# Writing out the looped blocks and attention steps of a product-key expert layer

## What was changed

`schedule` issues all 16 blocks of a pass as Python steps with integer block numbers, and `attention` all its steps, so that no engine has a loop, a jump back, or a semaphore count or address in a register. The work, its order on each engine and every wait keep their values.

```diff
         def schedule(eng, phase, body):
 
             base = phase * NB
-            first = min(2, NB) if NB >= 6 else NB
-            for n in range(-2, first):
+            for n in range(-2, NB):
                 body(base, base + n, n >= 0, 0 <= n + 1 < NB, n + 2 < NB, (base + n) % 2)
-            if first < NB:
-                with eng.Fori(first // 2, NB // 2 - 1) as pair_no:
-                    n = eng.snap(pair_no * 2 + base)
-                    body(base, n, True, True, True, 0)
-                    body(base, n + 1, True, True, True, 1)
-                body(base, base + NB - 2, True, True, False, 0)
-                body(base, base + NB - 1, True, False, False, 1)
...
-            first = 2 if NB >= 8 else NB + 2
-            for i in range(first):
+            for i in range(NB + 2):
                 one(i)
-            if first == 2:
-                pairs = (NB - 5) // 2
-                with eng.Fori(1, pairs + 1) as row:
-                    i = eng.snap(row * 2)
-                    body(i, 0, lambda j: True)
-                    body(i + 1, 1, lambda j: True)
-                for i in range(2 * pairs + 2, NB + 2):
-                    one(i)
```

## The program it belongs to

```python
x = x + 0.5 * ffn(layernorm(x))
x = x + attn(layernorm(x))
x = x + 0.5 * ffn(layernorm(x))

def ffn(h):                     # product keys: 4 heads, 128 + 128 keys, the 8 best pairs
    q = (h @ w_queries.T).reshape(b, t, 2, 4, 32)
    sim = einsum('btphn,hkpn->pbthk', q, keys)
    sx, ix = top_k(sim[0], 8);  sy, iy = top_k(sim[1], 8)
    scores, pos = top_k(all pairwise sums sx + sy, 8)
    indices = (ix * 128 + iy) at pos      # experts; the tables have 2048 rows
    ew = silu(einsum('btd,bthkd->bthk', h, down_embed[indices])) * softmax(scores)
    return mlp(h) + einsum('bthk,bthkd->btd', ew, up_embed[indices])

def attn(x):                    # no score matrix: running sums along the sequence
    q, k, v = split(rms_norm(x) @ w_qkv.T);  q, k = rms_norm(q), rms_norm(k)
    w = exp(k)
    y = sigmoid(q) * cumsum(w * v) / (cumsum(w) + 1e-6)
    u, g = split(y @ w_swiglu.T)
    return x + (u * silu(g)) @ w_out.T
```

## Where the time went without the edit

| what | value |
|---|---|
| median of three runs | 1798.4 us (1797.66 to 1801.33) |
| profiled execution: its own time, its span | 1799.86 us, 1797.8 us |
| busy: TensorE, its weight loads, VectorE | 1601.5, 1432.1, 1668.3 us |
| busy: ScalarE, GpSimd | 930.1, 350.2 us |
| chain that ended last: VectorE, TensorE, "issue" | 47%, 23%, 15% |
| mean granted TensorE clock over the span | 0.967 |
| 392.1 to 438.4 us, one looped block: TensorE, VectorE busy of 46.3 us | 41.37, 46.14 us |
| VectorE's wait at L1118 for the gates (L620), whole span | 42.9 us |
| instruction queues | 3.05 and 0.77 MB, 0.9% of the DMA engines' span |

### Profiler output for the unedited kernel

How to read it: one execution, slowest core, us unless ns; L and a number is a source line. 1 busy time by engine, 2 the same in 40 slices (tenths; PEclk the granted TensorE clock), 3 DMA queues, 4 the chain that set the end, 5 groups by cost and what they waited for, 6 DMA issues and landing times.

```text
span 1797.8 us, 57273 instructions
## 1 busy us (share of the span) xinstructions
PE 1601.5 (89%) x21680; PEld 1432.1 (80%) x21680; DVE 1668.3 (93%) x6374; ACT 930.1 (52%) x2128; POOL 350.2 (19%) x304
## 2 busy tenths in 40 slices
PE   3899999999999999888888689999999998989997
PEld 1788878888888888888788468888888888888887
DVE  5999999999999999968887599999999999999994
ACT  4554555555555555325667455555555555545541
POOL 3111111111111111046665111110111111111100
PEclk8999999999999999988999889999999999999999
DMA  5111111111111111100000011111111110101111
GB/s 164 26 25 26 26 27 25 27 26 27 26 26 26 26 26 26 26 2 1 0 0 1 1 25 31 31 32 32 31 32 31 30 27 22 29 24 30 31 31 36
DMA packets 34120, 48.92 MB, mean 27 GB/s; under 512 B 4528, under 2 KB 14896, under 8 KB 33712
## 3 DMA queue, kind: packets, MB, share of 16 engines
q1 hardware_dynamic: 33840, 45.11, 10.4%
HBM read 7.34 MB, written 4.19 MB: 6 GB/s over the span
## 4 chain that ended last, share of the span: by engine, by line
DVE 47%; PE 23%; issue 15%; DMA 4%; ACT 4%; SPq 4%; POOL 2%; DVEq 1%; ACTq 0%; POOLq 0%
PE acc L631 9%; DVE hot_b L1108 6%; DVE sg L1118 5%; DVE idx_y L973 4%; DMA vbd<-vw 4%; PE gate L620 4%; DVE pos L999 4%; DVE cand_x L955 3%; DVE top_y L960 3%; DVE idx_x L969 3%; DVE score L992 2%; SPq L542 2%; PE gate L354 2%; DVE vw L1089 2%; DVE hot_a L1077 2%
## 5 line engine op out<-in xcount | busy, mean ns | idle before, releaser
L631 PE MATMUL acc<-upw,sg 128*128 128x128 f32 x4096 | 490.4, 278 | 22.2 <-DVE sg L1118 22.2
L631 PEld LDWEIGHTS acc<-upw,sg 128*128 128x128 f32 x4096 | 474.5, 193 | 33.6 <-DVE sg L1118 29.3
L754 ACT ACTIVATE sg<-stream 128x512 f32<-128x512 f32 x512 | 306.1, 599 | 295.8 <-PE stream L598 264.9
L596 PE MATMUL stream<-xs,down 128*128 128x128 f16 x2048 | 352.6, 220 | 0.0
L597 PE MATMUL stream<-xs,down 128*128 128x128 f16 x2048 | 352.4, 220 | 0.0
L598 PE MATMUL stream<-xs,down 128*128 128x128 f16 x2048 | 352.2, 220 | 0.0
L1118 DVE TENSOR_TENSOR sg<-sg,gate 128x1024 f32<-128x1024 f32 x256 | 305.3, 1217 | 43.2 <-PE gate L620 42.9
L620 PEld LDWEIGHTS gate<-vbd,hot_b 128*128 128x128 f16 x8192 | 268.4, 101 | 84.7 <-DVE sg L1118 47.7
L620 PE MATMUL gate<-vbd,hot_b 128*128 128x64 f16 x8192 | 277.7, 197 | 65.3 <-DMA vbd<-vw 51.6
L1108 DVE TENSOR_TENSOR hot_b<-iota_b,b 128x4096 f16<-128x4096 f16 x128 | 290.4, 2291 | 0.0
L746 ACT COPY cand_x<-stream 128x64 f32<-128x64 f32 x128 | 27.3, 213 | 425.7 <-DVE idx_y L973 223.5
(11 more groups left out here) (148 smaller groups left out, 2667.3 us busy)
## 6 DMA issues: line engine op xcount, KB each, us to landing
vbd<-vw SPq DMA_DIRECT2D x128, 192.0 KB, 3.7
vbd<-vw SPq DMA_DIRECT2D x128, 64.0 KB, 2.0
out<-x_all SPq DMA_DIRECT2D x16, 256.0 KB, 3.4
sg<-down_t SPq DMA_DIRECT2D x1, 1024.0 KB, 7.7
x_all<-x SPq DMA_DIRECT2D x1, 512.0 KB, 4.2
sg<-w_gu_t SPq DMA_DIRECT2D x1, 256.0 KB, 5.6
w_qkv<-w_qkv_t SPq DMA_DIRECT2D x1, 192.0 KB, 3.6
sg<-w_queries SPq DMA_DIRECT2D x1, 128.0 KB, 4.0
```

Source lines behind the costliest of these rows:

```text
L596: pe.matmul(o, down[:, 0, e], xs[:, odd, 0, tok], start=True, stop=False)
L631: pe.matmul(acc[:, t, :], sg[:, t % 2, a, :], upw[:, a, :], start=(a == 0), stop=False)
L754: act.activation(sg[:, t % 2, 4 * j:4 * j + 4, :].rearrange("p a t -> p (a t)"), stream[:, bank(f"down {t}", j), :], ACT.Silu).then_inc(dn ...
```

## On the chip

Run time went up by 0.84%.

The written-out kernel took 1817.26 us (1816.99 to 1817.72), the looped one 1798.03 us in the same comparison. The ratio is 1.0084, 95% interval 1.0048 to 1.0119: slower by 8 parts in 1000, or about 15 us (0.0084 x 1798 us), which is clear of noise but under 2%; the difference of the medians is 19 us. The profiled spans are 1815.2 and 1797.8 us, 17.4 us apart.

The account below looks back on a forecast made before the run. The prediction took VectorE as full in the feed-forward passes, with TensorE almost without slack, and the engines' mutual waits as the attention's path. It summed 6.4 - 2.8 = 3.6 us more to 1802 us, 8 in 10 between 1785 and 1816 us.

Parts of the forecast that it names:

- The loops' role: TensorE, feed-forward passes: a jump back splits the pause, 1.6 us before and 0.6 us after; the clock stays at 1.00.
- the transfer of the weights: TensorE at a feed-forward block's start: it stood 2.4 us waiting for this, then ran at a granted 0.50.
- the term for the falls: Feed-forward passes: the ten blocks behind a jump become like the others, 10 x (0.86 - 0.22) = 6.4 us more.
- The attention: Attention steps: written out, each of ten looped steps saves 0.28 us of 12.71 us, 2.8 us less in all.
- The sum: Whole kernel: 6.4 - 2.8 = 3.6 us more, giving 1802 us.
- The sign: Whole kernel: slower, chance 0.40, against 0.33 faster and 0.27 the same.
- The way to the other side: Feed-forward blocks: written out, they mostly escape falls; some 13 us of waits go too, about 1783 us; chance of faster 0.33.

## Review

### Why the prediction found the cause and missed the size

- **Main cause.** The written-out kernel is slower because TensorE's clock falls in far more of its feed-forward blocks. TensorE stands once in each block ahead of the gates of the second tile, until the one-hot weights have landed by DMA and VectorE's first gate product has freed the gates' PSUM bank. In the written-out kernel this opening pause comes in one piece of 1.9 to 2.7 us in nearly every block. The granted clock falls from 1.00 to 0.50 behind it in 26 of the 28 inner blocks (blocks 1 to 14 of both passes), where the looped kernel had a fall in 11. VectorE, which is busy for 46.1 of 46.3 us in an undisturbed block, then waits 1.2 to 1.7 us for the gates. These waits grew from 17.7 to 38.1 us. With nine extra matmuls ahead of the pause, which shorten it to 0.4 us, and nothing else changed, every fall in these blocks was gone and the kernel went from 1817.3 to 1776.4 us; five of them did as well, with 1.3 us of pause left.
- **The pause alone costs nothing.** Where a wait of 1.8 us was added ahead of ten blocks, eight of the other blocks had opening pauses of 1.6 to 2.4 us, kept the clock at 1.00, and VectorE did not wait for their gates. In the written-out kernel the 26 blocks with a fall have all the waits, and the two without one have none; in the looped one 1.3 of the 17.7 us came without a fall. The loss comes with the fall.
- **A pattern that the Trainium skill knows.** "TensorE: Matmul & The Clock Gate", section "HAM oscillation — how this bites in real kernels", describes a kernel whose TensorE waits for a DMA in each round of its loop, drops to the half clock each time, and starts every round slow. The trace shows the same drop: in one block 2.7 us of waiting for the weights, then a clock of 0.52 to 0.62. It differs in what TensorE waits for: in 16 of the 26 blocks with a fall the pause ended with VectorE's product and not with the DMA.
- **The loops' role was read rightly.** The prediction said that the jump back of TensorE's loop cuts the pause in two and so keeps the clock. A 1.8 us wait for VectorE's one-hots, with a constant count, put into the written-out TensorE stream ahead of each of the ten blocks that had followed a jump, brought 1817.3 us down to 1792.0 us, with no fall in those ten; TensorE's loop put back alone gave 1796.8 us. The prediction named the transfer of the weights as what ends the pause; that holds for the block that it read, and in most blocks of the written-out kernel VectorE's product came last.
- **The step that failed is the term for the falls.** The prediction moved only the ten blocks behind a jump to the average of the other eighteen, 10 x 0.64 = 6.4 us. But the eighteen did not stay at 0.86 us each: they rose from 15.5 to 24.9 us, and the ten from 2.2 to 13.2 us. So the term was 20.4 us. The average of the looped kernel was itself held down by the jumps. With the 1.8 us wait added ahead of the ten blocks alone, those ten kept their clock, and the other eighteen, in which nothing was changed, fell in 10 cases and not in 17 as without it. Falls come in rows: in the profiles of the looped kernel, of the written-out one, and of the one with the added wait, a block without a jump or added wait in front, whose predecessor had fallen in its opening pause, fell too in 30 of 32 cases; behind an inner block that had not fallen there it was 9 of 25 (one block behind a fall in a jump's own pause is left out). Without the jumps the row runs on: 14 blocks in the first pass, 10 in the second. Why a fall is followed by the next was not tested.
- **The attention was right.** 2.8 us less were forecast for the ten looped steps, read from one step that was already written out; 2.7 us were measured from step 2 to step 12, 3.2 us for the whole attention. Whether the register work or the jumps had cost them was not separated.
- **The sum.** Forecast were 6.4 - 2.8 = 3.6 us more and 1802 us (range 1785 to 1816). The ratio 1.0084 is 15 us more, about 1813 us and inside the range; the median of the written-out kernel, 1817.3 us, lies just above it. The sign and the mechanism held, and the loss was four to five times the forecast.
- **The way to the other side did not come.** It said that written-out blocks might mostly escape the falls and end at about 1783 us. They escaped in 2 of 28. With the pause shortened by matmuls the written-out kernel does end there and lower, at 1776 us.
- **What stays open.** With five matmuls ahead of the pause the looped kernel took 1788.5 us against 1776.6 us written out. Of the 12 us, about 1 us is the attention as a whole and 9 us are VectorE's waits behind jumps. How much of that is the jump and how much the matmuls that do not fit behind it, was not separated.

### What to carry to other kernels

When a change takes a stop out of TensorE's stream, ask where the time goes: where a partner engine sets the pace, as VectorE does here, it comes back as a longer pause elsewhere, and whether the clock survives that pause can be worth more than the stop. A rate of clock falls read from the old kernel is not a rate for the new one, since what is removed may be what kept the falls rare. Where TensorE stands for a short while in every round and its clock falls behind it, a few matmuls ahead of the wait, into a bank that is about to be overwritten, can be worth far more than their time; they must fit in the pause. Look up in the trace which of several awaited things came last before blaming one of them.

### What was not expected of the hardware

- Pauses of 1.9 to 2.7 us came before the falls in 26 of 28 blocks of the written-out kernel; with five matmuls ahead of it and about 1.3 us left, the clock fell in 0 of 28.
- The same pause does not always lead to a fall: in the looped kernel 8 of the 18 blocks without a jump in front kept 1.00 with pauses of 2.0 to 2.4 us, in the written-out one 2 of 28 with pauses of 1.5 and 2.0 us. Falls come in rows.
- TensorE's jump back at the end of a loop over two blocks takes it 1.6 to 2.1 us each time in the looped kernel, while VectorE's loop over the same blocks shows no gap: its blocks come every 46.2 to 46.4 us with a jump between them or without.
- 1.1 us of extra matmuls in each of 30 blocks, 33 us of added TensorE work, made the written-out kernel 41 us quicker.
